# Attention by column halves: values by head, broadcast denominators, division ahead of one projection per pair

## The chip, the cores and the metric

One Trainium2 chip, all eight cores, each with one batch element. The metric is the device time of the slowest core, in microseconds; before the change it is 253.17 us (median of 3 runs, 253.15 to 253.57).

## The reference

Per batch element: cross-attention of 256 queries (width 128) to 1601 context rows (width 128) with 16 heads of 64, and then a mixture of experts. With LN the layer norm:

```
q = LN(x) Wq + bq;  k = ctx Wk + bk;  v = ctx Wv + bv
P = softmax(q k^T / 8)            # per head, over 1601 keys
x = x + tanh(g_xattn) * ( sum over heads of (P v) Wo[h] + bo )
x = x + tanh(g_ffn) * ( expert_shared(LN(x)) + sum over the top 2 of 7 experts )
```

The change lies in the attention alone.

## The kernel before, in words

The heads go in eight pairs, j = 0 to 7 (`NP`). The keys go in seven units per pair, u = 0 to 6 (`UNITS`): six of two key tiles (256 keys) and one of 65 keys. Below, "phase u" of pair j is one pass of the inner loop, the same on each engine.

All is written out by hand: each engine has its own program, in order, and semaphores are the only link. In phase u of pair j:

- **PE (TensorE)**: `scores(j, u)` (L987 spreads the negated row maxima, L993 adds K Q in three passes); `maxima(j+1, u+1)` (L963, a coarse product that gives the next pair's row maxima); `keys` of a next pair in phases 0, 1, 3 and 5 (L897); in phase 2 `sum_probabilities(j-1)` (L1022) and `project(j-1)` (L1031); `queries(j+2)` in phase 4 (L897); `transpose_maxima` in phase 6; `values` for the next quad of heads in some phases (L897, in phases 3, 4 and 6 of pairs 0 to 5, and in phase 1 of the even ones); last `weighted_values(j, u-1)` (L1011).
- **ACT (ScalarE)**: exponentials (L484), the high parts of keys and queries (L464, L459), copies of the values (L470), in phase 0 the copy of the previous pair's O out of PSUM (`copy_o`, L489), and in some phases an expert's weights (L496).
- **VectorE (DVE)**: `unit_maximum` (L622), the low parts of keys (L615) and queries, in phase 2 `denominators(j-1)` (L640, L644) and `accumulate(j-1)` (L654), in some phases the low part of an expert's weights (L670). For the last pair it also adds the probabilities (L679 to L691).
- **POOL (GpSimd)**: `add_probabilities`, the elementwise sum of the unit's probabilities into `den` for pairs 0 to 6 (L395, L398, L401), and `fold_probabilities` (L406).

**Denominators before.** `den` [128 keys, 2 heads, 256 queries] is the stationary operand of four matmuls (two heads, two query tiles) against two columns of ones. The result is a column per head and query tile; VectorE takes the reciprocal of 128x4 numbers, scales them by tanh(g), and each is a per-partition factor in `accumulate`, after the projection.

**Weighted values before.** L1011 has 64 stationary columns, so it fills one half of the array's columns. For each head the two key tiles go to different halves ("side"), so PV [128, 512] holds a partial sum of even and one of odd tiles for each head. `project` multiplies PV's copy by `wo2`, in which each head's Wo is held twice, once per half, and so adds the two partial sums: four matmuls per pair.

**Banks.** PSUM has five banks for scores and maxima (`R`), two for all small products (`W`), and one for PV. The banks of `W` are taken in turn in the order that `bank_order` writes out, from `small_jobs`. `w_for(job)` makes PE wait until the job two before it has been read (`freed_by`): keys by L615, values by ACT's L470, denominators by L640 (`den_read`), the projection by the last L654 (`acc_done`).

A matmul in fp32 (weighted values, denominators, projection) is two records in the trace; one in fp32r (scores, keys) is one.

**The end.** After the last pair: L691 (VectorE folds `den`), L1022, L640, L644, L1031 beside these, four L654; then 24 transposes that only keep PE's clock up (L1042), the layer norm's statistics on VectorE, and the transposes of xn (L1116) that start the experts.

## Time and profile before

| | us |
|---|---|
| median of 3 runs | 253.17 |
| profiled execution | 253.4 |
| its span, slowest core | 251.6 |
| spans of the eight cores | 249.2 to 251.6 |
| PE busy in it | 240.0 (95%) |
| VectorE busy | 174.4 (69%) |
| ACT busy | 129.1 (51%) |
| POOL busy | 128.8 (51%) |

The span is the time from the first to the last instruction of one core; the run's own time holds some 1.8 us more. An engine's busy time is the sum of stretches in which it has an instruction under way. In the timelines, a row is a run of like instructions on one engine: start, duration of the whole run, engine, line, what it writes and reads, shapes, how many; in brackets the idle time before it and what ended it. "PEld" is the weight load, which runs beside PE's matmuls.

### The profile page before, as it was taken

To read this page: it belongs to the slowest core of one execution; us is meant where nothing else is said; L and a number is where in the kernel's file an instruction comes from. 1 tells how busy PE (TensorE), PEld (TensorE's weight loads), DVE (VectorE), ACT (ScalarE), POOL (GpSimd) and SP (SyncE) were. 2 spreads that over 40 slices of the span, in tenths; PEclk is the share of its full clock that TensorE was granted. 3 is DMA by queue.
4 is the path that set the end of the run, shared out by engine and by line. 5 is a ranking of instruction groups with operands and counts; after the bars stand their busy time and mean duration, and the time that the engine had idled before them with its cause. 6 is when DMAs were issued, how large, how long until landed. Compare 5 with 4: busy or idle time off the path is not lost.

```text
span 251.6 us, 5536 instructions; the slowest of 8 cores (249.2 to 251.6 us)
## 1 busy us (share of the span) xinstructions
PE 240.0 (95%) x2099; PEld 185.3 (74%) x2099; DVE 174.4 (69%) x340; ACT 129.1 (51%) x258; POOL 128.8 (51%) x92
## 2 busy tenths in 40 slices
PE   4978899999999999999999999999999998999994
PEld 4847677767776877777677776877676765899994
DVE  2388375356748696889597959896894166559875
ACT  2342475446354646664765566455634534066663
POOL 4496017689877465765757475667659400100000
PEclk9995999999999999999999999999999999799999
DMA  5990000000007003030311032000000000000000
GB/s 161 207 200 5 3 1 3 0 4 0 4 0 173 1 3 86 7 84 0 86 42 47 4 86 66 22 3 0 3 0 3 0 4 0 3 0 1 3 0 23
DMA packets 11369, 8.41 MB, mean 33 GB/s; under 512 B 1534, under 2 KB 10960, under 8 KB 11344
## 3 DMA queue, kind: packets, MB, share of 16 engines
q1 hardware_dynamic: 11024, 7.92, 13.3%
q8 instruction: 18, 0.29, 0.5%
q10 hardware_dynamic: 320, 0.14, 0.2%
q14 instruction: 7, 0.06, 0.1%
HBM read 7.92 MB, written 0.13 MB: 32 GB/s over the span
## 4 chain that ended last, share of the span: by engine, by line
PE 91%; DVE 5%; ACT 1%; DMA 1%; issue 1%; POOL 0%; DVEq 0%; ACTq 0%
PE PV L1011 20%; PE W L897 19%; PE R L993 14%; PE R L987 9%; PE R L1137 6%; PE R L963 5%; PE W L1031 3%; PE W L1022 3%; PE PV L1042 2%; PE PV L1169 2%; PE W L1169 1%; PE W L972 1%; DMA x<-in_x 1%; DVE cmax L622 1%; PE W L1137 1%; DVE kT L615 1%
## 5 line engine op out<-in xcount | busy, mean ns | idle before, releaser
L484 ACT ACTIVATE probs<-R 128x512 f32<-128x512 f32 (+1 forms) x112 | 57.3, 564 | 76.9 <-PE R L993 65.5
L622 DVE TENSOR_REDUCE cmax<-R 128x2 f32<-128x512 f32 (+1 forms) x112 | 65.4, 627 | 28.3 <-PE R L963 28.3
L398 POOL TENSOR_TENSOR den<-den,probs 128x1024 f32<-128x1024 f32 x28 | 66.6, 2377 | 33.2 <-ACT probs L484 32.3
L1011 PE MATMUL PV<-probs,vs 128*64 128x256 f32 (+1 forms) x416 | 57.0, 393 | 0.1
L993 PE MATMUL R<-qT,kT 64*128 64x256 f32 (+1 forms) x624 | 45.8, 276 | 0.0
L993 PEld LDWEIGHTS R<-qT,kT 64*128 64x128 f32 (+1 forms) x624 | 43.7, 181 | 2.0
L1011 PEld LDWEIGHTS PV<-probs,vs 128*64 128x64 f32 (+1 forms) x416 | 25.0, 136 | 18.0 <-ACT probs L484 6.2
L395 POOL TENSOR_TENSOR den<-probs 128x1024 f32<-128x1024 f32 x7 | 16.6, 2371 | 27.8 <-ACT probs L484 27.8
L897 PE MATMUL W<-ctxT,wk_s 128*128 128x512 f32 (+1 forms) x96 | 27.9, 400 | 0.0
L615 DVE SCALAR_TENSOR_TENSOR kT<-W,bcol,kT 128x512 fp32r<-128x512 f32 (+1 forms) x32 | 20.2, 630 | 10.7 <-ACT kT L464 10.7
L897 PE MATMUL W<-wv_s,ctxT 128*128 128x256 f32 (+1 forms) x156 | 26.7, 308 | 0.3 <-ACT vs L470 0.3
L987 PE MATMUL R<-mrow,ones_r 64*128 64x512 f32 (+1 forms) x112 | 26.6, 470 | 0.4 <-issue 0.4
L987 PEld LDWEIGHTS R<-mrow,ones_r 64*128 64x128 f32 (+1 forms) x112 | 10.1, 175 | 21.8 <-issue 14.1
L963 PE MATMUL R<-kT,qT 64*128 64x256 f32 (+1 forms) x224 | 23.2, 285 | 2.2 <-DVE cmax L622 1.6
L897 PEld LDWEIGHTS W<-wv_s,ctxT 128*128 128x128 f32 (+1 forms) x156 | 21.8, 200 | 1.8 <-ACT vs L470 0.7
L470 ACT ACTIVATE vs<-W 128x512 f32<-128x512 f32 (+1 forms) x28 | 15.8, 566 | 12.2 <-PE W L897 11.9
L464 ACT ACTIVATE kT<-W,bcol 128x512 fp32r<-128x512 f32 (+1 forms) x32 | 19.1, 596 | 4.7 <-PE W L897 4.6
L963 PEld LDWEIGHTS R<-kT,qT 64*128 64x128 f32 x224 | 17.9, 191 | 3.8 <-DVE cmax L622 2.1
L897 PEld LDWEIGHTS W<-ctxT,wk_s 128*128 128x128 f32 x96 | 15.3, 193 | 4.6
L1137 PE MATMUL R<-xnT,w_spare 128*128 128x256 f32 (+1 forms) x102 | 13.2, 279 | 0.0
L670 DVE TENSOR_TENSOR w_spare<-w_raw,w_spare 128x960 fp32r<-128x960 f32 x7 | 13.1, 1874 | 0.0
L406 POOL TENSOR_TENSOR den<-den 128x512 f32<-128x512 f32 x7 | 12.8, 1831 | 0.5
(136 smaller groups left out, 287.8 us busy)
## 6 DMA issues: line engine op xcount, KB each, us to landing
w_raw<-in_L_ffn_routed_gate SPq DMA_DIRECT2D x7, 176.0 KB, 2.5
w_raw<-in_L_ffn_routed_up SPq DMA_DIRECT2D x7, 176.0 KB, 2.4
wo<-in_L_xattn_Wo SPq DMA_DIRECT2D x2, 512.0 KB, 11.8
w_raw<-in_L_ffn_routed_down SPq DMA_DIRECT2D x14, 64.0 KB, 2.4
ctx_raw<-in_ctx SPq DMA_DIRECT2D x3, 256.0 KB, 3.8
wq_raw<-in_L_xattn_Wq SPq DMA_DIRECT2D x1, 448.0 KB, 7.3
wk_raw<-in_L_xattn_Wk SPq DMA_DIRECT2D x1, 448.0 KB, 8.5
wv_raw<-in_L_xattn_Wv SPq DMA_DIRECT2D x1, 384.0 KB, 9.6
```

The lines of the kernel that those rows point to most:

```text
L395: pool.tensor_tensor(den[:, j % 2], probs[:, (U - 1) % RING], probs[:, U % RING], ALU.add).then_inc(den_added, 1)
L398: pool.tensor_tensor(den[:, j % 2], den[:, j % 2], probs[:, U % RING], ALU.add).then_inc(den_added, 1)
L464: act.activation(kT[:, j % 2, 0, at:at + n], w_bank(("K", j, c))[:, 0:n], ACT.Identity, bias=bcol[:, BK + j:BK + j + 1]).then_inc(k_hi, 1)
L484: act.activation(probs[0:n, U % RING, h, 0:m * SQ], r_bank(("S", j, u, h))[0:n, 0:m * SQ], ACT.Exp).then_inc(exp_done, 1)
L615: dve.scalar_tensor_tensor(kT[:, j % 2, 1, at:at + n], w_bank(("K", j, c))[:, 0:n], bcol[:, BK + j:BK + j + 1], kT[:, j % 2, 0, at:at + n] ...
L622: dve.tensor_reduce(cmax[:, j % 2, :, h, u], r_bank(("M", j, u, h)).rearrange("p (t k) -> p t k", t=QT)[:, :, 0:w], AX.X, ALU.max).then_in ...
L897: last = pe.matmul(o, stationary(s), moving(m), start=start and i == 0, stop=stop and i == 2)
L963: last = pe.matmul(banks[h][:, t * SQ:t * SQ + n], qT[rows, j % 3, 0, t * P:(t + 1) * P], kT[rows, j % 2, 0, at:at + n], start=True, stop= ...
L987: pe.matmul(banks[h][0:w, 0:m * SQ], ones_r[rows, 0:w], mrow[rows, j % 2, 0:m * SQ], start=True, stop=False, skip_group_check=True)
L993: last = pe.matmul(banks[h][0:w, i * SQ:(i + 1) * SQ], kT[rows, j % 2, s, at:at + w], qT[rows, j % 3, r, :], start=False, stop=(s, r) == P ...
L1011: last = pe.matmul(PV[side * DH:(side + 1) * DH, h * SQ:(h + 1) * SQ], vs[0:w, q % 2, kt, a, :], probs[0:w, U % RING, h, i * SQ:(i + 1) * ...
L1137: last = pe.matmul(o[0:n, :], expert(e)[:, s, part * HID + at:part * HID + at + n], xnT[:, m, :], start=(i == 0), stop=(i == 2))
```

## The change

Each head of a pair gets a column half of its own: head h's weighted values of all 13 key tiles are summed in PV[half h, 0:256]. The denominators come from a block of ones as the stationary operand (64 columns) against `den`, again one head per half, so each denominator lies in 64 partitions, in the layout of O. VectorE takes the reciprocal of 128x256 numbers, and `normalise_values` multiplies O by it and by tanh(g) ahead of the projection. `wo2` holds a pair's two heads one under the other, and `project` is two matmuls per pair; `accumulate` is one plain addition.

The order changes too. PE's `sum_probabilities(j-1)` stays in phase 2, behind the weighted values; VectorE's `normalise_values(j-1)` is in phase 3, behind the maxima and the keys; `project(j-1)` and `accumulate(j-1)` are in phase 4, and so is the projection's place in the order of W. For the last pair VectorE no longer adds the last unit nor folds: PE sums both halves of `den` and the last unit's probabilities by itself, and VectorE multiplies straight out of PSUM. The loads of bv and Wo follow the layout.

```diff
     if u == 2 and j:
-        jobs += [("den", j - 1), ("o", j - 1)]
+        jobs.append(("den", j - 1))
+    if u == 4 and j:
+        jobs.append(("o", j - 1))
     if u == 4 and j + 2 < NP:
...
     xnT = sb("xnT", [P, 2, SQ], F32R)
-    brow, bcol = sb("brow", [2 * H, P]), sb("bcol", [P, 2 * H])
+    brow, bcol = sb("brow", [NB, P]), sb("bcol", [P, NB])
     warm = sb("warm", [P, 1])
-    wo2 = sb("wo2", [P, H, D])
+    wo2 = sb("wo2", [P, NP, D])
     bo_row = sb("bo_row", [1, D])
...
     den = sb("den", [P, 2, 2, 2 * SQ], F32, attn_only)
-    drec, rden = sb("drec", [P, 2 * QT], F32, attn_only), sb("rden", [P, 2, 2 * QT], F32, attn_only)
+    rden = sb("rden", [P, SQ], F32, attn_only)
+    o_raw = sb("o_raw", [P, SQ], F32, attn_only)
     vs = sb("vs", [P, 2, KT, QH, DH], F32, attn_only)
-    o_sb = sb("o_sb", [P, 2, 2 * SQ], F32, attn_only)
+    o_sb = sb("o_sb", [P, 2, SQ], F32, attn_only)
     attn_only.close()
...
         if kind == "o":
-            return acc_done, 2 * QT * (key[1] + 1)
+            return acc_done, key[1] + 1
         if kind in ("q", "mT", "den"):
...
         for a in range(2):
-            sp.dma_start(wo2[a * DH:(a + 1) * DH, :, :], Wo.rearrange("h f d -> f h d")).then_inc(wo_loaded, 16)
+            sp.dma_start(wo2[a * DH:(a + 1) * DH, :, :], Wo.rearrange("(j a) f d -> a f j d", a=2)[a]).then_inc(wo_loaded, 16)
         sp.dma_start(bo_row[0:1, :], bo.rearrange("(a n) -> a n", a=1)).then_inc(bo_loaded, 16)
...
         def copy_o(j):
-            for s in range(2):
-                act.wait_ge(pv_done[s], NU * (j + 1))
-            act.activation(o_sb[:, j % 2, :], PV[:, :], ACT.Copy).then_inc(o_copied, 1)
+            for h in range(2):
+                act.wait_ge(pv_done[h], NU * (j + 1))
+            if j:
+                act.wait_ge(o_norm, j)
+            act.activation(o_raw[:, :], PV[:, 0:SQ], ACT.Copy).then_inc(o_copied, 1)
...
                     expert_hi(EXPERT_IN[(j, u)])
-        copy_o(NP - 1)
...
-        def denominators(j):
+        def normalise_values(j):
+
             dve.wait_ge(den_ps, j + 1)
-            dve.reciprocal(drec[:, :], w_bank(("den", j))[:, 0:2 * 2 * QT:2]).then_inc(den_read, 1)
-            dve.wait_ge(den_read, j + 1)
+            if j:
+                dve.wait_ge(o_norm, j)
+            dve.reciprocal(rden[:, :], w_bank(("den", j))[:, 0:SQ]).then_inc(den_read, 1)
+            if j == NP - 1:
+                for h in range(2):
+                    dve.wait_ge(pv_done[h], NU * (j + 1))
+            else:
+                dve.wait_ge(o_copied, j + 1)
             if j == 0:
                 dve.wait_ge(gate_done, 1)
-            dve.tensor_scalar(rden[:, j % 2, :], drec[:, :], tg[:, 0:1], None, ALU.mult).then_inc(rden_ready, 1)
+            if j >= 2:
+                dve.wait_ge(o_ps, j - 1)
+            dve.wait_ge(den_read, j + 1)
+            dve.scalar_tensor_tensor(o_sb[:, j % 2, :], PV[:, 0:SQ] if j == NP - 1 else o_raw[:, :], tg[:, 0:1], rden[:, :],
+                                     ALU.mult, ALU.mult).then_inc(o_norm, 1)
...
             dve.wait_ge(o_ps, j + 1)
-            dve.wait_ge(rden_ready, j + 1)
+            if j:
+                dve.wait_ge(acc_done, j)
             if j == 1:
                 dve.wait_ge(x1_ready, 1)
-            for i in range(2 * QT):
-                if 2 * QT * j + i >= QT:
-                    dve.wait_ge(acc_done, 2 * QT * j + i - QT + 1)
-                dve.scalar_tensor_tensor(x1[:, i % QT, :], w_bank(("o", j))[:, i * D:(i + 1) * D], rden[:, j % 2, i:i + 1], x1[:, i % QT, :],
-                                         ALU.mult, ALU.add).then_inc(acc_done, 1)
+            dve.tensor_tensor(x1[:, :, :], w_bank(("o", j))[:, 0:QT * D].rearrange("p (t d) -> p t d", t=QT), x1[:, :, :],
+                              ALU.add).then_inc(acc_done, 1)
...
             dve.wait_ge(crow_read, 1)
-            dve.wait_ge(acc_done, 2 * QT)
+            dve.wait_ge(acc_done, 1)
             dve.tensor_tensor(x1[:, :, :], x1[:, :, :], crow[:, :].unsqueeze(1).to_broadcast([P, QT, D]), ALU.add).then_inc(x1_ready, 1)
...
                 dve.tensor_tensor(den[:, j % 2], probs[:, (U - 1) % RING], probs[:, U % RING], ALU.add).then_inc(last_added, 1)
-            elif UNITS[u][1] == 2:
+            else:
                 dve.wait_ge(last_added, den_count(j, u) - 1)
                 dve.tensor_tensor(den[:, j % 2], den[:, j % 2], probs[:, U % RING], ALU.add).then_inc(last_added, 1)
-            else:
-                dve.wait_ge(last_added, den_count(j, u) - 1)
-                dve.tensor_tensor(den[0:KLAST, j % 2, :, 0:SQ], den[0:KLAST, j % 2, :, 0:SQ], probs[0:KLAST, U % RING, :, 0:SQ],
-                                  ALU.add).then_inc(last_added, 1)
-
-        def fold_last():
-            j = NP - 1
-            dve.wait_ge(last_added, den_count(j, NU - 1))
-            dve.tensor_tensor(den[:, j % 2, :, 0:SQ], den[:, j % 2, :, 0:SQ], den[:, j % 2, :, SQ:2 * SQ], ALU.add).then_inc(den_ready, 1)
...
                     keys_lo(*keys_in(j, u))
-                if u == 2 and j:
-                    denominators(j - 1)
+                if u == 3 and j:
+                    normalise_values(j - 1)
+                if u == 4 and j:
                     accumulate(j - 1)
...
                     expert_lo(EXPERT_LO_IN[(j, u)])
-        add_last_probabilities(NU - 1)
-        fold_last()
-        denominators(NP - 1)
+        normalise_values(NP - 1)
         accumulate(NP - 1)
...
-        statistics(((acc_done, 4 * NP - 1), (acc_done, 4 * NP)))
+        statistics(((acc_done, NP), (acc_done, NP)))
         normalise(1)
...
                 pe.wait_ge(o_copied, j)
-            for h in range(2):
-                a = 2 * (j % 2) + h
-                for i in range(m):
-                    kt, side = t0 + i, (t0 + i + h) % 2
-                    last = pe.matmul(PV[side * DH:(side + 1) * DH, h * SQ:(h + 1) * SQ], vs[0:w, q % 2, kt, a, :],
-                                     probs[0:w, U % RING, h, i * SQ:(i + 1) * SQ], start=(u == 0 and h == 0), stop=(kt >= KT - 2),
+            for i in range(m):
+                for h in range(2):
+                    last = pe.matmul(PV[half_rows(h), 0:SQ], vs[0:w, q % 2, t0 + i, 2 * (j % 2) + h, :],
+                                     probs[0:w, U % RING, h, i * SQ:(i + 1) * SQ], start=(t0 + i == 0), stop=(t0 + i == KT - 1),
                                      skip_group_check=True)
-                    if h == 1 or m == 1:
-                        last.then_inc(pv_done[side], 1)
+                    if i == m - 1:
+                        last.then_inc(pv_done[h], 1)
         def sum_probabilities(j):
+
             bank = w_for(("den", j))
             pe.wait_ge(den_ready, j + 1)
-            for i in range(2 * QT):
-                h, t = i // QT, i % QT
-                last = pe.matmul(bank[:, 2 * i:2 * i + 2], den[:, j % 2, h, t * P:(t + 1) * P], ones[:, 0:2], start=True, stop=True)
+            for h in range(2):
+                last = pe.matmul(bank[half_rows(h), 0:SQ], ones[:, 0:DH], den[:, j % 2, h, 0:SQ], start=True, stop=True, skip_group_check=True)
+            last.then_inc(den_ps, 1)
+
+        def sum_last_probabilities(bank):
+
+            j = NP - 1
+            pe.wait_ge(last_added, den_count(j, NU - 2))
+            for t in range(2):
+                for h in range(2):
+                    pe.matmul(bank[half_rows(h), 0:SQ], ones[:, 0:DH], den[:, j % 2, h, t * SQ:(t + 1) * SQ], start=(t == 0), stop=False,
+                              skip_group_check=True)
+
+        def sum_last_unit(bank):
+            j, U = NP - 1, NU * NP - 1
+            pe.wait_ge(exp_done, 2 * U + 2)
+            for h in range(2):
+                last = pe.matmul(bank[half_rows(h), 0:SQ], ones[0:KLAST, 0:DH], probs[0:KLAST, U % RING, h, 0:SQ], start=False, stop=True,
+                                 skip_group_check=True)
             last.then_inc(den_ps, 1)
...
             bank = w_for(("o", j))
-            pe.wait_ge(o_copied, j + 1)
+            pe.wait_ge(o_norm, j + 1)
             pe.wait_ge(wo_loaded, 32)
-            for i in range(2 * QT):
-                h = i // QT
-                last = pe.matmul(bank[:, i * D:(i + 1) * D], o_sb[:, j % 2, i * P:(i + 1) * P], wo2[:, 2 * j + h, :], start=True, stop=True)
+            for t in range(QT):
+                last = pe.matmul(bank[:, t * D:(t + 1) * D], o_sb[:, j % 2, t * P:(t + 1) * P], wo2[:, j, :], start=True, stop=True)
             last.then_inc(o_ps, 1)
...
                     keys(*keys_in(j, u))
-                if u == 2 and j:
-                    sum_probabilities(j - 1)
+                if u == 4 and j:
                     project(j - 1)
...
                     weighted_values(j - 1, NU - 1)
+                if u == 2 and j:
+                    sum_probabilities(j - 1)
+        bank = w_for(("den", NP - 1))
+        sum_last_probabilities(bank)
         weighted_values(NP - 1, NU - 1)
-        sum_probabilities(NP - 1)
+        sum_last_unit(bank)
         project(NP - 1)
...
             pe.wait_ge(wr_split, 1)
-            pe.wait_ge(acc_done, 4 * NP)
+            pe.wait_ge(acc_done, NP)
             for t in range(QT):
```

## Rows read from the trace of the kernel before

**Rows 1.** The page, the chain that ended last, by engine:
```profile
PE 91%; DVE 5%; ACT 1%; DMA 1%; issue 1%; POOL 0%; DVEq 0%; ACTq 0%
```

**Rows 2.** Busy time by stretch, the attention: PE, PEld, DVE, ACT, POOL, clock, DMA:
```profile
26.40:214.00 187.60, 185.06 (x1731) 135.08 (x1731) 132.81 (x223) 102.15 (x198) 112.06 (x58) 1.00 0.10 25
```

**Rows 3.** Timeline of pair 5, phases 2 and 3, all engines:
```profile
158.48 0.41 PE L963 MATMUL R<-kT,qT 64*128 64x256 f32 x4
...
158.82 1.05 PE L1022 MATMUL W<-ones,den 128*128 128x2 f32 x8
158.91 1.29 DVE L622 TENSOR_REDUCE cmax<-R 128x2 f32<-128x512 f32 x2 [0.90 <-PE R L963]
...
159.73 1.14 PE L1031 MATMUL W<-wo,o_sb 128*128 128x128 f32 x8
159.92 2.37 POOL L398 TENSOR_TENSOR den<-den,probs 128x1024 f32<-128x1024 f32 x1 [0.90 <-ACT probs L484]
...
160.33 1.98 DVE L644 TENSOR_SCALAR rden<-drec,tg 128x4 f32<-128x4 f32 x1
...
160.80 1.08 PE L1011 MATMUL PV<-probs,vs 128*64 128x256 f32 x8
...
161.81 0.50 PE L987 MATMUL R<-mrow,ones_r 64*128 64x512 f32 x2
...
162.40 1.12 DVE L654 SCALAR_TENSOR_TENSOR x<-W,rden,x 128x128 f32<-128x128 f32 x4
...
162.85 0.40 PE L963 MATMUL R<-kT,qT 64*128 64x256 f32 x4
...
163.18 0.52 PE L897 MATMUL W<-ctxT,wk_s 128*128 128x66 f32 x3
163.45 1.28 DVE L622 TENSOR_REDUCE cmax<-R 128x2 f32<-128x512 f32 x2
...
163.58 0.98 PE L897 MATMUL W<-wv_s,ctxT 128*128 128x256 f32 x6
...
164.64 0.28 DVE L615 SCALAR_TENSOR_TENSOR kT<-W,bcol,kT 128x66 fp32r<-128x66 f32 x1
```

**Rows 4.** Timeline, PE, the weighted values of a last unit (two matmuls):
```profile
153.58 0.65 PE L1011 MATMUL PV<-probs,vs 65*64 65x256 f32 x4
```

**Rows 5.** Lines L804, L774, L749 on VectorE: count, duration in ns, starts, shapes:
```profile
L804 DVE RECIPROCAL top<-top x1: 153/153/153, 230.2 to 230.2; 128x2 f32<-128x2 f32 x1
...
L774 DVE RECIPROCAL route<-route x1: 240/240/240, 224.6 to 224.6; 128x14 f32<-128x14 f32 x1
...
L749 DVE TENSOR_TENSOR xnT<-R,xnT x1: 424/424/424, 219.8 to 219.8; 128x256 fp32r<-128x256 f32 x1
```

**Rows 6.** Timeline of PE, pair 5, phase 4: maxima, queries, values:
```profile
166.56 0.39 PE L963 MATMUL R<-kT,qT 64*128 64x256 f32 x4
166.88 0.62 PE L897 MATMUL W<-xnT,wq_s 128*128 128x256 f32 x3
167.34 0.75 PE L897 MATMUL W<-wv_s,ctxT 128*128 128x256 f32 x5
```

**Rows 7.** The end of the attention: timeline, and busy time with the clock:
```profile
212.88 1.02 PE L1022 MATMUL W<-ones,den 128*128 128x2 f32 x8 [1.03 <-DVE den L691]
...
213.94 0.18 DVE L640 RECIPROCAL drec<-W 128x4 f32<-128x4 f32 x1 [1.21 <-PE W L1022]
...
215.33 3.85 PE L1042 MATMUL PV<-ident 128*128 128x128 f32 x24
215.57 1.13 DVE L654 SCALAR_TENSOR_TENSOR x<-W,rden,x 128x128 f32<-128x128 f32 x4 [1.19 <-PE W L1031]
...
214.10:217.40 3.30, 3.30 (x18) 3.30 (x17) 2.04 (x11) 0.00 (x0) 0.00 (x0) 0.50 0.00 0
```

**Rows 8.** Span and mean granted clock of two cores:
```profile
core 3: 249.2 us, clock 0.986
core 4: 251.6 us, clock 0.980
```

More of the change, by code:

```diff
@@ L48 @@
 BQ, BK, BV = 0, NP, 2 * NP
+NB = 3 * NP
 EXPERT_IN = {(j, u): 2 * (j - 2) + (u == 5) for j in range(2, 6) for u in (2, 5)}
@@ L214, in build @@
     pv_done = [sem(f"pv_done{s}") for s in range(2)]
-    den_added, last_added, den_ready, den_ps, den_read, rden_ready = (
-        sem(n) for n in ("den_added", "last_added", "den_ready", "den_ps", "den_read", "rden_ready"))
-    o_copied, o_ps, acc_done = sem("o_copied"), sem("o_ps"), sem("acc_done")
+    den_added, last_added, den_ready, den_ps, den_read = (
+        sem(n) for n in ("den_added", "last_added", "den_ready", "den_ps", "den_read"))
+    o_copied, o_norm, o_ps, acc_done = sem("o_copied"), sem("o_norm"), sem("o_ps"), sem("acc_done")
     gate_done, bvw_ready, crow_ps, crow_read, x1_ready = (sem(n) for n in ("gate_done", "bvw_ready", "crow_ps", "crow_read", "x1_ready"))
@@ L295, in _ @@
         load_ctx(0)
-        for a in range(2):
-            sp.dma_start(brow[2 * NP:2 * NP + H, a * DH:(a + 1) * DH], bv).then_inc(bias_loaded, 16)
+        sp.dma_start(brow[BV:NB, :], bv.rearrange("(j a) f -> j (a f)", a=2)).then_inc(bias_loaded, 16)
         load_ctx(1)
@@ L364, in value_bias_row @@
             pool.wait_ge(wv_split, 2)
-            for a in range(2):
-                rows, heads = slice(a * DH, (a + 1) * DH), slice(a * H // 2, (a + 1) * H // 2)
-                cols = slice(BV + heads.start, BV + heads.stop)
-                steps[0] += 1
-                pool.tensor_tensor(bvw[rows, :, :], wo2[rows, heads, :], bcol[rows, cols].unsqueeze(2).to_broadcast([DH, H // 2, D]),
-                                   ALU.mult).then_inc(pool_step, 1)
-                pool.wait_ge(pool_step, steps[0])
-            half = H // 4
+            steps[0] += 1
+            pool.tensor_tensor(bvw[:, :, :], wo2[:, :, :], bcol[:, BV:NB].unsqueeze(2).to_broadcast([P, NP, D]), ALU.mult).then_inc(pool_step, 1)
+            pool.wait_ge(pool_step, steps[0])
+            half = NP // 2
             while half:
@@ L447, in bias_columns @@
             act.activation(bcol[:, BQ:BK], bank[:, BQ:BK], ACT.Copy, scale=QSCALE).then_inc(bias_cols, 1)
-            act.activation(bcol[:, BK:2 * H], bank[:, BK:2 * H], ACT.Copy).then_inc(bias_cols, 1)
+            act.activation(bcol[:, BK:NB], bank[:, BK:NB], ACT.Copy).then_inc(bias_cols, 1)
             act.wait_ge(bias_cols, 2)
@@ L1052, in _ @@
         bank = r_for("bias")
-        pe.wait_ge(bias_loaded, 16 * 4)
-        pe.transpose(bank[:, 0:2 * H], brow[:, :], ident[0:2 * H, 0:2 * H]).then_inc(bias_ps, 1)
+        pe.wait_ge(bias_loaded, 16 * 3)
+        pe.transpose(bank[:, 0:NB], brow[:, :], ident[0:NB, 0:NB]).then_inc(bias_ps, 1)
         transpose_ctx(0)
```

## The prediction

> **What bounds the kernel now.** I read the page first. The chain that ended last is 91% PE, and its largest lines are PE lines of the attention [rows 1]. A window over the attention alone shows PE busy for 185.06 of 187.60 us at the full granted clock [rows 2]: there TensorE is the bound, and any idle time put into it is paid in full. Then I read the timeline of one pair of heads (pair 5, phases u=2 and u=3), to see which instruction starts when, and what it waits for.
>
> In phase 2, L1022 (four two-column products per pair, eight records) starts at 158.82 and L1031 at 159.73, and the weighted values L1011 follow at 160.80 [rows 3]. So denominators cost 0.91 us and the projection 1.07 us of PE per pair. Both go at the pace of their 128-wide weights: some 0.11 us a record. In phase 3, keys(6,3) start at 163.18, values start at 163.58 [rows 3], 0.06 us after VectorE's last L654 (162.40 + 1.12 = 163.52). That is no accident: W has two banks used in turn, and the values of phase 3 need the bank of the job two before them, which is now the projection's, freed by that L654. This wait costs nothing today, since keys fill the time until then. It is the place to look at.
>
> **The change part by part.**
>
> *PE, denominators.* Two matmuls of 64x256 side by side in the two column halves, behind weighted values of the same shape. Price: a unit's four matmuls show as 1.08 us [rows 3], the last unit's two as 0.65 us [rows 4]; the two added cost 0.43 us. The phase goes 158.82 + 1.01 (L1011's start to the next L987) + 0.43 = 160.26 for the next scores, instead of 161.81: -1.55 us per pair.
>
> *PE, projection.* Four records where there were eight, so 1.07 / 2 = 0.54 us, now in phase 4. PE work per pair falls by 1.0 us. This happens in seven pairs.
>
> *PE, weighted values.* The same 26 matmuls per pair of the same shape; only halves and columns are paired otherwise. Each unit takes 1.01 us from start to start, 0.15 more than twice the 0.43 of two matmuls; an order of halves could win or lose at most about that, +-7 us over 48 units. I take 0, because today's order of halves (0,1,1,0) also goes in pairs of different halves, and the new one (0,1,0,1) can do no more than that.
>
> *ACT.* The copy of O shrinks from 512 to 256 columns; ACT isn't the bound: 0. *POOL.* One multiply fewer in the bias row; POOL adds of phase 3 end well before they are needed: 0. *DMA.* The queue of SP issues one load of bv less, and its two Wo loads carry half; nothing waits for these in the stretch read: 0.
>
> *VectorE, reciprocal.* It grows from 128x4 to 128x256. No row has this size. Two rows give its slope: 153 ns at 2 elements, 240 ns at 14 [rows 5], so 87 / 12 = 7.25 ns per element. An ordinary tensor_tensor of 256 elements takes 424 ns in all [rows 5], under 1.7 ns per element. By the slope it takes 0.153 + 254 x 0.00725 = 2.0 us; by the ordinary row 0.42 us, the lower end. I take 2.0, because the two rows are the same operation; upper end 2.3, as the 153 ns may be a floor that hides part of the slope. By it the stall below would be up to 0.3 us longer in each of five pairs, 1.5 us in all.
>
> *Where the reciprocal stands.* This is the term that decides. In the new order of W, the jobs around phase 3 are den(j-1), K(j+1,3), V: the values of phase 3 now need the bank of **den**, which the reciprocal frees. But VectorE does its reciprocal in phase 3 behind the maxima (j+1,4) and the low part of the keys (j+1,3). With scores at 160.26 and today's spacings [rows 3]: maxima on PE 160.26 + 1.04 = 161.30, keys 161.63, values could start at 162.03. VectorE: the maxima begin 0.60 us after PE's (163.45 against 162.85), though in phase 2 they begin 0.43 us after (158.91 against 158.48), the difference being L654 in front; so 161.73 to 163.01. The low part of the keys (L615, 0.28) follows the maxima directly, as now (164.64, at L622's end), and ends at about 163.2. So the reciprocal runs from 163.2 to 165.2. PE's values then start at 165.3, not at 162.03: **a stall of 3.3 us** (1.7 us with the reciprocal at 0.42).
>
> *Phase 4.* The projection waits for the division, which with two SBUF operands may also wait for POOL, as L644 does now: its 1.98 us end at 162.31, where POOL's L398 ends at 162.29 [rows 3]. POOL's add of phase 3 would run from 162.7 to 165.1, so the division is done at about 165.8, and PE is at its projection at 168.6: no cost. The values of phase 4 need the bank of **o** (two before them, with the queries between), freed by the addition into x1. Maxima on PE at 168.3, on VectorE to 170.0, addition 0.42: 170.4. PE would be there at 168.3 + 0.32 + 0.54 + 0.46 = 169.6 [rows 6]. Stall 0.85 us.
>
> Per pair with values in both phases (pairs 1 to 5): -1.55 + 3.3 + 0.54 + 0.85 = +3.1 us, in all **+15.6**. Pair 6 has no values: there the projection waits for the division (maxima, keys, reciprocal and division end on VectorE about 5.5 us after the scores of phase 3; PE arrives 4.1 after): -1.55 + 0.54 + 1.4 = **+0.4**. In pair 7 PE saves the same 1.0 us and waits some 0.4 for the division, since VectorE has one addition of probabilities instead of maxima and keys ahead of it: **-0.6**.
>
> *The end.* Today L640 starts at 213.94 and L654 ends at 216.70 [rows 7]: 2.8 us. Afterwards the sums are ready about 0.4 us earlier, since PE takes all but the last unit's in time that is now idle (1.03 us ahead of L1022), and VectorE's last two additions go. But then come the reciprocal 2.0, the division 0.5, the projection 0.8 to 1.3 and the addition 0.4, one behind the other, 3.7 to 4.2 us, and the statistics no longer begin beside the last L654 (0.3). That is 4.0 + 0.3 - 0.4 - 2.8 = **+1.1**. The 24 transposes that keep PE warm (3.85 us [rows 7]) come after the projection, and would now hold up the transposes of xn: **+0.8**.
>
> *The clock.* The granted clock fell to half, 1.2 GHz, in the window 214.10 to 217.40 [rows 7], right after PE had idled for 1.03 us and run the two-column products. PE would now be idle for 3.3 us in each of five pairs, more than what went before that fall. If each brings one stretch at half clock, as long as that window (3.3 us) or a little longer, PE loses half of it: 1.7 us. Five make **+8.5**; lower end 0 (core 3 shows a mean clock of 0.986, core 4 0.980 [rows 8], so one core can go without a fall that another has), upper end 17, two stretches each.
>
> Sum: 15.6 + 0.4 - 0.6 + 1.1 + 0.8 + 8.5 = +25.8 us. The sum is made on the profiled execution: 253.4 us, a span of 251.6 and 1.8 around it, so 279.2; the median shown is 253.17, 0.2 less, so I say 279.0.
>
> **Rivals.**
> 1. *The stall is there, the clock stays up.* For it: core 3's row [rows 8]. Against it: the stall is three times the idle time that preceded the fall. 279.0 - 8.5 = 270.5 us.
> 2. *The reciprocal runs at an ordinary pace* (0.42 us). Then the stall in phase 3 is 1.7 us: the five pairs 5 x 1.5 = +7.5, pair 6 about 0, pair 7 -0.6, the end 1.1 - 1.6 + 0.4, and of the clock's fall 0 to 4: 260 us, 257 to 264. Against it: the slope of [rows 5]. For it: those shapes are tiny.
> 3. *Faster.* The values' bank binds at nothing, since reciprocal and maxima are done before PE arrives, and PE's shorter work stands alone: seven pairs at -1.0, the end -1: 245 us. It decides at one place, VectorE's phase 3: PE gains 1.0 us a pair, so the two stalls together have to stay below that, and the reciprocal would have to end by about 162.2. Against it: the maxima and keys that stand ahead of it in VectorE's order end at 163.2, whatever the reciprocal costs.
> 4. *Two slow stretches behind each stall*: 287 us.
>
> **How the numbers follow.** Forecast (stall with the clock falling, 273 to 284) 0.63; rival 1 0.15; rival 2 0.09; rival 3 0.03; rival 4 0.10. The predicted time is the first. The range leaves out rival 2, rival 3 and part of 4: 267 to 287. Slower 0.95, faster 0.03, same 0.02 (a difference of 0.2% is about what a measurement of this kernel can tell from no change).
>
> **What the profile of the changed kernel would show.** L640's line (reciprocal) with about 2.0 us each, eight times. PE idle before the values of phase 3, in five pairs, some 3.3 us each, released by VectorE's reciprocal; before those of phase 4 some 0.9 us, released by the addition. In pair 6 the idle time is at the projection. PE busy of denominators and projection together about 1 us a pair, not 2. The clock line with several digits under 9 between the 5th and the 30th slice. I'm wrong if the reciprocal takes under 1 us, if PE's idle time lies elsewhere, or if the clock stays at full through the attention.

## The result, and the profile after

The changed kernel takes 278.06 us (median of 4 runs, 278.00 to 278.22), the kernel before on the same chip 253.37: a ratio of 1.097, with an interval of 1.096 to 1.099. The profiled execution has a span of 276.3 us on its slowest core (core 4), against 251.6. In some executions the cores of one die show a lower clock than the others and run some per cent longer (one of 282 us in experiment 1, for instance); the ratios leave these out.

The page of the changed kernel: busy time of PE, its weight loads (PEld), VectorE, ACT and POOL, and PE's granted clock in 40 slices, in tenths of full speed:

```profile
PE 245.7 (89%) x2043; PEld 185.2 (67%) x2043; DVE 165.0 (60%) x314; ACT 127.8 (46%) x257; POOL 126.7 (46%) x91
...
PEclk9975999999799959997999689998999999889999
```

PE has 56 records fewer, and yet is busy longer: 245.7 us and not 240.0. The clock digits say why. Between the 10th and the 30th slice there are five dips, where the kernel before had none in the attention. And PE waits. The waits of its weight loads (total us, times, longest):

```profile
PEld W L896 <- DVE rden L643: 14.5, 5, 2.9
...
PEld W L896 <- DVE x L663: 4.2, 5, 0.9
```

L896 is the projection of keys, queries and values (L897 before), L643 the reciprocal, L663 the addition into x1. Five waits of 2.9 us for the one (2.8 for the matmuls themselves), five of up to 0.9 for the other, both before `values`. The timeline of pair 5 shows where these stand; the rows answer to [rows 3, 6]:

```profile
178.15 1.08 PE L1008 MATMUL PV<-probs,vs 128*64 128x256 f32 x8
179.06 0.60 PE L1019 MATMUL W<-den,ones 128*64 128x256 f32 x4
179.60 0.50 PE L986 MATMUL R<-mrow,ones_r 64*128 64x512 f32 x2
...
180.97 0.52 PE L896 MATMUL W<-ctxT,wk_s 128*128 128x66 f32 x3
...
181.68 0.68 DVE L622 TENSOR_REDUCE cmax<-R 128x2 f32<-128x512 f32 x1
...
182.28 0.28 DVE L615 SCALAR_TENSOR_TENSOR kT<-W,bcol,kT 128x66 fp32r<-128x66 f32 x1
182.47 1.75 DVE L643 RECIPROCAL rden<-W 128x256 f32<-128x256 f32 x1
184.28 0.99 PE L896 MATMUL W<-wv_s,ctxT 128*128 128x256 f32 x6 [2.79 <-DVE rden L643]
184.36 0.49 DVE L654 SCALAR_TENSOR_TENSOR o_sb<-o_raw,tg,rden 128x256 f32<-128x256 f32 x1
...
185.19 1.97 PE L1008 MATMUL PV<-probs,vs 128*64 128x256 f32 x8
...
189.14 0.71 PE L1044 MATMUL W<-wo,o_sb 128*128 128x128 f32 x4
189.61 0.60 PE L896 MATMUL W<-xnT,wq_s 128*128 128x256 f32 x3
...
190.92 0.98 PE L896 MATMUL W<-wv_s,ctxT 128*128 128x256 f32 x6 [0.71 <-DVE x L663]
```

The denominators (L1019) are there from 179.06 on, but VectorE reads them at 182.47, behind the second half of the maxima and the keys, and 0.06 us after its end PE goes on. Then the weighted values take 1.97 us where the same eight records took 1.08 seven microseconds earlier: that is the clock. Busy time and granted clock (the value before the last two) in the five stretches:

```profile
69.00:72.50 3.50, 3.50 (x24) 2.39 (x24) 0.00 (x0) 0.56 (x1) 0.00 (x0) 0.52 0.02 5
96.40:103.30 6.90, 6.38 (x34) 4.70 (x35) 2.57 (x5) 1.30 (x3) 0.67 (x1) 0.51 0.28 81
127.20:130.60 3.40, 3.40 (x21) 2.16 (x22) 0.93 (x2) 0.60 (x1) 0.00 (x0) 0.50 0.41 118
154.40:161.30 6.90, 6.39 (x34) 4.71 (x35) 2.57 (x5) 1.31 (x3) 0.66 (x1) 0.51 0.27 78
185.20:188.60 3.40, 3.40 (x21) 2.17 (x22) 0.91 (x2) 0.60 (x1) 0.00 (x0) 0.50 0.00 0
```

One stretch at 1.2 GHz behind each stall, 24 us in all, each time with PE nearly always busy in it.

**Where the 24.7 us of span come from**, read from the starts of the scores in the two timelines of core 4. Pairs 1 to 5 together: +23.8. In pair 5, phase 2 goes from 4.37 to 2.82 us, phase 3 from 3.70 to 7.50, phase 4 from 3.65 to 5.75; the others stay. Pair 6: +0.1. Pair 7 to its last scores: -0.9. From there to the transposes of xn: 10.9 and not 9.3 us, +1.6. That is 24.6 of 24.7: ahead of pair 1 it is 0.1 less, behind the transposes of xn some 0.2 more.

### The profile page after: what moved, and what is told of

Same layout as the page of the kernel before. It is cut to its first block, busy times and chain, and to the rows that moved or that the text cites. A ratio compares the mean times of both kernels' runs of the same rounds, so it can differ in the third digit from the quotient of the medians.

```text
span 276.3 us, 5406 instructions; the slowest of 8 cores (271.8 to 276.3 us)
## 1 busy us (share of the span) xinstructions
PE 245.7 (89%) x2043; PEld 185.2 (67%) x2043; DVE 165.0 (60%) x314; ACT 127.8 (46%) x257; POOL 126.7 (46%) x91
## 4 chain that ended last, share of the span: by engine, by line
PE 82%; DVE 12%; issue 3%; DMA 1%; ACT 1%; POOL 0%; DVEq 0%
PE PV L1008 20%; PE W L896 17%; PE R L992 14%; PE R L986 9%; DVE cmax L622 5%; PE R L1153 5%; PE R L962 5%; DVE rden L643 4%; PE PV L1055 2%; DVE kT L615 2%; PE PV L1185 2%; PE W L1185 1%; PE W L1019 1%; PE W L971 1%; DMA x<-in_x 1%
## 5 line engine op out<-in xcount | busy, mean ns | idle before, releaser
L1008 PE MATMUL PV<-probs,vs 128*64 128x256 f32 (+1 forms) x416 | 61.4, 416 | 0.0
L992 PE MATMUL R<-qT,kT 64*128 64x256 f32 (+1 forms) x624 | 48.5, 288 | 0.0
L992 PEld LDWEIGHTS R<-qT,kT 64*128 64x128 f32 (+1 forms) x624 | 46.9, 194 | 2.3
L896 PE MATMUL W<-wv_s,ctxT 128*128 128x256 f32 (+1 forms) x156 | 29.3, 328 | 17.1 <-DVE rden L643 13.9
L1008 PEld LDWEIGHTS PV<-probs,vs 128*64 128x64 f32 (+1 forms) x416 | 26.3, 143 | 19.1 <-ACT probs L483 6.0
L896 PEld LDWEIGHTS W<-wv_s,ctxT 128*128 128x128 f32 (+1 forms) x156 | 23.6, 216 | 20.3 <-DVE rden L643 14.5
L986 PE MATMUL R<-mrow,ones_r 64*128 64x512 f32 (+1 forms) x112 | 28.1, 498 | 0.1
L896 PE MATMUL W<-ctxT,wk_s 128*128 128x512 f32 (+1 forms) x96 | 27.3, 394 | 0.0
L962 PE MATMUL R<-kT,qT 64*128 64x256 f32 (+1 forms) x224 | 23.8, 291 | 2.1 <-DVE cmax L622 1.6
L962 PEld LDWEIGHTS R<-kT,qT 64*128 64x128 f32 x224 | 18.6, 198 | 3.8 <-DVE cmax L622 2.1
L896 PEld LDWEIGHTS W<-ctxT,wk_s 128*128 128x128 f32 x96 | 15.2, 192 | 4.5
L643 DVE RECIPROCAL rden<-W 128x256 f32<-128x256 f32 x8 | 14.0, 1750 | 2.1 <-PE W L1035 2.1
```

The source lines that it names most:

```text
L643: dve.reciprocal(rden[:, :], w_bank(("den", j))[:, 0:SQ]).then_inc(den_read, 1)
L896: last = pe.matmul(o, stationary(s), moving(m), start=start and i == 0, stop=stop and i == 2)
L962: last = pe.matmul(banks[h][:, t * SQ:t * SQ + n], qT[rows, j % 3, 0, t * P:(t + 1) * P], kT[rows, j % 2, 0, at:at + n], start=True, stop= ...
L986: pe.matmul(banks[h][0:w, 0:m * SQ], ones_r[rows, 0:w], mrow[rows, j % 2, 0:m * SQ], start=True, stop=False, skip_group_check=True)
L992: last = pe.matmul(banks[h][0:w, i * SQ:(i + 1) * SQ], kT[rows, j % 2, s, at:at + w], qT[rows, j % 3, r, :], start=False, stop=(s, r) == P ...
L1008: last = pe.matmul(PV[half_rows(h), 0:SQ], vs[0:w, q % 2, t0 + i, 2 * (j % 2) + h, :], probs[0:w, U % RING, h, i * SQ:(i + 1) * SQ], start ...
```

## The experiments

All times are set against the kernel before, run on the same chip; the ratio is given for that reason, and chips differ by about 1% (253 to 256 us for the kernel before).

**1. The reciprocal alone, moved to the head of phase 3.**

```diff
             for u in range(NU):
+                if u == 3 and j:
+                    reciprocals(j - 1)
                 if j == NP - 1 and u >= 2:
                     add_last_probabilities(u - 1)
```

`reciprocals` is the wait for the denominators and the reciprocal, taken out of `normalise_values`.

> VectorE takes the reciprocal at the head of phase 3, ahead of the maxima and the keys, and nothing else moves. Theory (the values' bank in phase 3 is held by the reciprocal, which stands behind 2.7 us of other VectorE work, and the clock falls behind that stall): PE's idle time before the values of phase 3 goes from 2.8 us to under 0.4 us in all five pairs, the clock stays at full from the start's ramp to the end of the attention, and the time falls by 5 x 2.5 us of stall and some 10 us of clock: 253 to 257 us. Rival (the reciprocal's length is what costs, wherever it stands): the time stays above 270 us, as the maxima then come 1.75 us late and PE waits for them instead.

Measured: ratio 1.032 (1.026 to 1.039), 262.7 us. Timeline of pair 5 on core 2:

```profile
164.74 1.76 DVE L642 RECIPROCAL rden<-W 128x256 f32<-128x256 f32 x1 [0.18 <-PE W L1023]
...
165.99 0.52 PE L900 MATMUL W<-ctxT,wk_s 128*128 128x66 f32 x3
166.41 1.22 DVE L622 TENSOR_REDUCE cmax<-R 128x2 f32<-128x512 f32 x2
166.55 0.98 PE L900 MATMUL W<-wv_s,ctxT 128*128 128x256 f32 x6
...
167.11 2.37 POOL L397 TENSOR_TENSOR den<-den,probs 128x1024 f32<-128x1024 f32 x1 [0.46 <-ACT probs L483]
...
167.74 2.02 DVE L655 SCALAR_TENSOR_TENSOR o_sb<-o_raw,tg,rden 128x256 f32<-128x256 f32 x1
...
169.69 1.15 DVE L680 TENSOR_TENSOR w_spare<-w_raw,w_spare 128x960 fp32r<-128x960 f32 x1
...
170.96 1.27 DVE L622 TENSOR_REDUCE cmax<-R 128x2 f32<-128x512 f32 x2
...
172.16 0.40 DVE L664 TENSOR_TENSOR x<-W,x 128x256 f32<-128x256 f32 x1
```

The reciprocal is as long as ever, and the values of phase 3 follow the keys at 166.55: the stall is gone, and two thirds of the loss with it. So its place behind the maxima and keys was needed for the stall; its length alone doesn't make it. That refutes the rival. But it isn't the 253 to 257 us that were expected, for two reasons.

The first is in the rows: the division, 0.49 us long in the changed kernel, takes 2.02, and it ends at 169.76, 0.3 us after POOL's addition (167.11 + 2.37 = 169.48). What stands behind it on VectorE is late, and PE waits for the addition into x1 ahead of the values of phase 4, up to 1.9 us in each of five pairs:

```profile
PEld W L900 <- DVE x L664: 8.4, 5, 1.9
```

In the changed kernel, the stall had hidden this: the division started at 184.36, when POOL's addition was all but over (it ended at 184.43).

The second is the clock, which was expected to stay at full. It did so in the attention of cores 0, 6 and 7; in the other five it fell in one to three stretches, with the same five waits in all. By the starts of the scores, pairs 1 to 5 take 124.6 us in cores 0, 6 and 7 and 126.1 to 129.2 in the others, against 120.5 in the kernel before. So of what is left in these pairs, 4.1 us are waits less the saved matmuls, and up to 4.6 more are the clock.

**2. A copy instead of the reciprocal.**

```diff
-            dve.reciprocal(rden[:, :], w_bank(("den", j))[:, 0:SQ]).then_inc(den_read, 1)
+            dve.tensor_copy(rden[:, :], w_bank(("den", j))[:, 0:SQ]).then_inc(den_read, 1)
```

> The 128x256 reciprocal is replaced by a copy of the same shape in the same place, so O is multiplied by the denominators and not divided. Theory: the copy takes about 0.4 us instead of 1.75, so each stall of phase 3 shrinks from 2.8 to about 1.5 us but stays, as 1.2 us of it come from the maxima and keys ahead. Five pairs save 6.8 us, the end 1.3, and the clock falls less often or not at all (another 5 to 12 us): 258 to 265 us. Rival (the reciprocal's length alone makes the stall): no idle time is left before the values, 251 to 254 us.

Measured: ratio 1.046 (1.042 to 1.050), 267.0 us. The copy takes 0.41 us and the stalls stay, at 1.5:

```profile
PEld W L896 <- DVE rden L643: 7.8, 5, 1.6
```

The size of the stall is as expected: what is left, 1.5 us, is the 1.1 us of maxima and keys, and the copy. The rival, for which no idle time would be left, is out. The time is above what was expected, 258 to 265 us, since the clock falls here too, in four or five stretches in every core, behind stalls of 1.5 us. Pairs 1 to 5 take 133.8 to 135.4 us by core. As an estimate, those of experiment 3 below (134.3, at full clock) less five times the 1.34 us that the copy is shorter would be 127.6: so the clock costs 6 to 8 us here.

**3. The stall left as it is, PE kept busy in it.**

```diff
                 if value_group(j, u):
+                    if u == 3 and j:
+                        fill(26)
                     values(*value_group(j, u))
```

`fill` issues 26 transposes of the identity into `PV[:, 256:384]`.

> The order is as in the changed kernel; PE runs 26 transposes of the identity (about 0.11 us each at full clock, 2.8 us in all) into an unused half of the PV bank right ahead of the values of phase 3, in the time in which it is now idle, so the stall stays and PE is busy in it. Theory (the clock's fall is a cost of its own): no stretch at half clock in the attention, the five stalls still wait for the reciprocal, and the time falls by about half of the 24 us that core 4 now spends at half clock, less what the slower PE hides: 265 to 269 us. Rival (PE's slower clock hides behind the other engines): 276 to 279 us.

The transposes go to the bank in which PV is being summed, and the sums come out wrong by that; the rest of PE's work and the waits are the same. In pair 5 of core 1 the transposes start at 172.73, the reciprocal ends at 175.63, and the values start at 175.68: they still wait for it. Measured: ratio 1.058 (1.053 to 1.063), 269.6 us. Busy time in 160 us of the attention, with the clock, first in this kernel, then in the changed one:

```profile
40.00:200.00 160.00, 156.40 (x1458) 115.23 (x1454) 100.76 (x169) 82.12 (x161) 98.20 (x52) 1.00 0.11 28
```

```profile
40.00:200.00 160.00, 142.88 (x1236) 101.55 (x1234) 93.29 (x158) 76.06 (x150) 91.73 (x49) 0.93 0.11 28
```

The clock stays at full in all eight cores until the end of the attention, and 1.097 goes to 1.058: **the clock's fall costs about 10 us of the 24.7** (0.039 x 253.4). The starts of the scores say the same: pairs 1 to 5 take 134.3 us in each core here, 144.3 in core 4 of the changed kernel. The other 14.7 are the waits and the longer end, less the saved matmuls.

**4. Also the projection behind the values of phase 4**, in the order of W too, on top of experiment 1. PE's program (the list of jobs and VectorE's program change in the same way):

```diff
-                if u == 4 and j:
-                    project(j - 1)
                 if u == 4 and j + 2 < NP:
                     queries(j + 2)
...
                 if value_group(j, u):
                     values(*value_group(j, u))
+                if u == 4 and j:
+                    project(j - 1)
```

> The reciprocal at the head of phase 3, and besides PE's projection behind the values of phase 4, in the order of W too, with VectorE's addition behind the low part of the queries. Theory (the values of phase 4 wait 0.7 us for the bank of the projection): that idle time goes in five pairs, 3 to 4 us below the kernel with the reciprocal moved alone, 250 to 253 us. Rival (the wait moves to another place): within 1 us of that kernel.

Measured: ratio 1.019 (1.015 to 1.022). The values no longer wait, but now the projection does, for the bank of the queries, which VectorE frees just as late: the wait moved, as the rival said, while the time fell by 1.4% all the same, more than the rival's 1 us.

```profile
PEld W L1048 <- DVE qT L609: 7.7, 5, 1.7
```

The starts of the scores tell the two apart. Pairs 1 to 5 take 123.6 us in every core, only 0.9 less than in the cores of experiment 1 whose clock stayed up: that much is the wait, and within the rival's 1 us. The rest fits the clock, which stays at full here in the attention of all eight cores, behind five waits of up to 1.7 us. Why it fell in experiment 1 and not here isn't shown.

**5. The division with an operand in PSUM**, on top of 4: the reciprocal is written back to the denominators' bank, and the division follows at once, so the bank is free only after the division. Two things change at a time, the operand and the place.

```diff
-            dve.reciprocal(rden[:, :], w_bank(("den", j))[:, 0:SQ]).then_inc(den_read, 1)
+            dve.reciprocal(w_bank(("den", j))[:, 0:SQ], w_bank(("den", j))[:, 0:SQ]).then_inc(den_read, 1)
```

> On top of the reciprocal at the head of phase 3 and the projection behind the values of phase 4: the reciprocal is written back into the bank of the denominators in PSUM, and the division follows it at once, ahead of the maxima; so the division has one operand in SBUF and one in PSUM. Theory (with both operands in SBUF the division, 2.0 us where it needs 0.49, waits for POOL's addition, and the 1.8 us of idle PE at the projection come from that): the division takes 0.5 us in every pair, the idle time at the projection goes, some 0.6 us of it comes back ahead of the values of phase 3, whose bank is now held until the division; net 5 x 1.1 us below the kernel before this edit, a ratio of 0.99 to 1.00 to the original. Rival (the 2.0 us have another cause, as a late copy of O): the division stays near 2 us and PE's idle time moves ahead of the values of phase 3, ratio 1.02 or more.

Measured: ratio 1.014 (1.010 to 1.019). The division's line:

```profile
L658 DVE SCALAR_TENSOR_TENSOR o_sb<-o_raw,tg,W x7: 479/479/481, 65.9 to 205.9; 128x256 f32<-128x256 f32 x7
```

It takes 0.48 us in all seven pairs; in experiment 1 the same operation with both operands in SBUF had a median of 2.01. That length is as the theory said, but most of these seven can't say why. In pairs 2 to 6 the division begins when POOL's addition is in its last 0.1 us, and in pair 7 POOL adds nothing, so the new place alone may be enough. Only pair 1 has the division fully or all but fully beside an addition, in every core; here core 4, where POOL ends at 66.38 and the division at 66.39:

```profile
64.01 2.37 POOL L397 TENSOR_TENSOR den<-den,probs 128x1024 f32<-128x1024 f32 x1
65.91 0.48 DVE L658 SCALAR_TENSOR_TENSOR o_sb<-o_raw,tg,W 128x256 f32<-128x256 f32 x1
```

With two operands in SBUF, the divisions of pairs 2 to 6 in experiment 1 end 0.28 us after POOL's addition, so this one would have ended at 66.66. The gain was smaller than expected, and the two ratios' intervals overlap: pairs 1 to 5 together are 0.3 us shorter than in experiment 4, pair 6 is 1.0 shorter. 0.7 us of stall came back ahead of the values, as expected, and at the projection 0.9 us stayed, which wasn't: the low part of the queries stands behind the maxima of phase 4, with or without POOL.

**6. The end cut by query tiles**, on top of 5: two reciprocals of 128 columns, with the division and projection of the first beside the second, and 12 of the transposes that keep PE busy ahead of the projection, with 16 and not 24 left behind it.

```diff
+            for t in range(QT):
+                cols = slice(t * P, (t + 1) * P)
+                dve.reciprocal(rden[:, cols], w_bank(("den", j))[:, cols]).then_inc(den_read, 1)
...
+                dve.scalar_tensor_tensor(o_sb[:, j % 2, cols], PV[:, cols], tg[:, 0:1], rden[:, cols],
+                                         ALU.mult, ALU.mult).then_inc(o_norm, 1)
...
+        for _ in range(WARM_BEFORE):
+            pe.transpose(R[:, 0, 0:P], ident[:, :], ident[:, :])
         project(NP - 1)
```

> The same, and the end of the last pair cut by query tiles: reciprocal and division of 128 columns, then of the other 128, the two projections in two banks, two additions; 12 transposes that keep PE busy go ahead of the projection, and 16 instead of 24 behind it. Theory (the end is a chain of one 1.75 us reciprocal, division, projection and addition on an idle PE, with PE's warm-up in the way afterwards): the second reciprocal hides the first tile's projection only in part, but the chain to the statistics shortens by 0.3 to 0.6 us and the transposes of xn start 1 to 1.5 us earlier against the end of the additions: 1.5 to 2 us below the kernel without it. Rival (two short reciprocals with their fixed cost make it no shorter): within 0.5 us.

Measured: ratio 1.004 (1.000 to 1.008), some 2.5 us below experiment 5. Timeline of core 7:

```profile
213.77 0.96 DVE L680 RECIPROCAL rden<-W 128x128 f32<-128x128 f32 x1 [2.13 <-PE W L1063]
...
215.13 0.95 DVE L680 RECIPROCAL rden<-W 128x128 f32<-128x128 f32 x1
...
217.04 0.29 DVE L692 TENSOR_TENSOR x<-R,x 128x128 f32<-128x128 f32 x1 [0.38 <-PE R L1075]
...
218.96 0.60 DVE L597 TENSOR_SCALAR xn<-x,meanvar,rstd 128x128 f32<-128x128 f32 x2 [0.82 <-POOL rstd L365]
219.46 0.49 PE L1165 MATMUL R<-ident,xn 128*128 128x128 f32 x2 [0.70 <-DVE xn L597]
```

From the first reciprocal to the transposes of xn it is 5.69 us; in the changed kernel it is 7.28 (236.24 to 243.52). 1.3 of these 1.6 us came from the warm-up that no longer stands in the way: PE now waits for xn, not the other way round. The chain to xn itself got 0.2 us shorter, less than the 0.3 to 0.6 expected. The other 0.9 of the 2.5 us isn't in these rows; the ratios' intervals, 0.4 to 0.5% to each side, are wide enough to hold it.

**7. The changed kernel again**, on the chip of experiments 5 and 6.

> The changed kernel as it is, on the chip of this call, as the yardstick for the other two: 1.09 to 1.10 times the original by either theory. The five stalls of 2.8 us ahead of the values of phase 3 are there in every core; how many stretches at half clock a core shows may differ.

Measured: ratio 1.100 (1.093 to 1.107). The same five waits of 2.9 us; here some cores have five dips of the clock with three long ones.

**8. All waits moved off**: reciprocal at the head of phase 3, into SBUF; division in phase 4, behind the queries; projection and addition in phase 5; the end as in experiment 6.

```diff
+                if u == 4 and j:
+                    normalise_values(j - 1)
+                if u == 5 and j:
+                    accumulate(j - 1)
...
-    if u == 4 and j:
+    if u == 5 and j:
         jobs.append(("o", j - 1))
```

> The reciprocal at the head of phase 3, into SBUF, so the bank of the denominators is free with it; the division in phase 4 behind the low part of the queries, where a wait for POOL holds nothing up; the projection and the addition in phase 5, behind the keys, in the order of W too; the end cut by tiles as before. Theory (all that the change lost in the pairs is waits for a bank of W and for POOL, and the matmuls it saves are real): PE waits under 0.3 us ahead of the values of phase 3 and not at all at the projection, so a pair of phases costs PE 1.0 us less than in the original; 5 x 1.3 us below the kernel with the cut end, a ratio of 0.975 to 0.985 to the original. Rival (some other cost of the change, as the matmuls by column halves, eats the saving): ratio 0.99 or more with no idle time of PE left to name.

Measured: ratio 0.990 (0.988 to 0.992), 250.7 us: **1.0% faster than the kernel before**. PE, pair 5:

```profile
158.09 0.60 PE L1045 MATMUL W<-den,ones 128*64 128x256 f32 x4
158.62 0.50 PE L1012 MATMUL R<-mrow,ones_r 64*128 64x512 f32 x2
...
159.99 0.52 PE L922 MATMUL W<-ctxT,wk_s 128*128 128x66 f32 x3
160.55 0.99 PE L922 MATMUL W<-wv_s,ctxT 128*128 128x256 f32 x6
...
162.48 0.50 PE L1012 MATMUL R<-mrow,ones_r 64*128 64x512 f32 x2
```

Phase 2 takes 2.82 us (4.37 before), phase 3 3.86 (3.70), phase 4 3.64 (3.65), phase 5 3.63 (3.19): together 1.0 us less per pair, what the matmul count said. The ratio is still above the 0.975 to 0.985 expected, at the 0.99 that the rival gave, but not for the rival's reason, since there is idle time of PE left to name: 1.5 us in pair 6, where phase 4 is short and the projection waits for a division that meets POOL, and 1.1 us in pair 1 at the product for the bias row.

**9. These two as well.** Pairs 6 and 7 divide in phase 3, the bias row's product goes to phase 6.

```diff
-                if u == 4 and j:
+                if u == (4 if j < NP - 2 else 3) and j:
                     normalise_values(j - 1)
...
-    if (j, u) == (1, 5):
+    if (j, u) == (1, 6):
         jobs.append("crow")
```

> As the kernel with the projection in phase 5, and two places more: in pairs 6 and 7 the division goes to phase 3, right behind the keys, and the product for the bias row goes from phase 5 to phase 6 of pair 1. Theory (pair 6's 1.8 us of idle PE is a division that waits for POOL's addition of phase 4, and pair 1's 1.4 us is PE waiting for the bank of the keys): both go, 2.5 to 3 us less, a ratio of 0.975 to 0.985 to the original. Rival (the division meets POOL's addition of phase 3 instead, and the maxima behind it come late): ratio 0.985 to 0.995.

Measured: ratio 0.980 (0.974 to 0.986), 249.6 us. In the attention PE has no wait left for W above 1.0 us. In pair 6 the division does meet POOL's addition, as the rival said, and takes 2.01 us, but nothing waits for it. In pair 1 part of the wait only moved: phase 5 is 1.6 us shorter than in experiment 8, phase 6 0.9 longer. Against the kernel before, by the starts of the scores in core 4 of each, pairs 1 to 5 take 4.3 us less, pair 6 1.0 less and pair 7, to its last scores, 1.1 less. This is the fastest version of the study.

## Why the prediction came out near, and which steps were off

The forecast was 279.0 us, in a range of 267 to 287; measured were 278.06. The mechanism was right, several sizes weren't, and they partly made up for each other. That the time is within 1 us is in part luck: in pairs 1 to 5 the terms without the clock were forecast 1.8 us too high, and the clock 1.5 us too low.

- *PE's work.* Phase 2 went from 4.37 to 2.82 us: -1.55, as forecast. The projection costs 0.47 and not 0.54: four records at the 0.11 to 0.12 us a record that the denominators showed, and not half of the old projection's 1.07.
- *The order of halves.* Taken at 0. Eight records of weighted values at full clock take 1.08 us before and after.
- *The reciprocal: mis-sized.* 2.0 us was forecast, 1.75 measured. The slope from 2 to 14 elements (7.25 ns) was too steep; from 2 elements to 256 it is (1.750 - 0.153) / 254 = 6.3 ns. The ordinary pace would have been 0.41 (experiment 2). The iterative divide that the Trainium skill names (VectorE: DVE Perf Modes, "First, the fixed hardware budget") fits the order of size, but the estimate worked out from its repeat count, 2.13 us, is too long: the measurement decides.
- *The stall in phase 3.* 2.8 us instead of 3.3, 0.25 of the difference from the reciprocal, 0.1 from counting the idle time from the end of the keys and not from where the values could start. Place and cause as forecast, in five pairs (experiment 1).
- *Phase 4.* 0.71 us in the timeline of pair 5, 0.85 forecast.
- *The clock: mis-sized.* Forecast 8.5 us, one stretch of 3.3 us for each stall. In core 4 two of five were twice as long, 24 us at half clock in all; experiment 3 puts their cost at about 10 us. Half of the time at half clock would be 12. Part of the difference may be the idle time inside the stretches, 0.5 us in each of the two long ones.
- *Pairs 1 to 5, sum*: +23.8 measured, 15.6 + 8.5 = 24.1 forecast. Without the clock they are +13.8, by experiment 3, for 15.6; the clock is 10.0 for 8.5. (The terms of a pair as they stand add up to 3.14, five pairs to 15.7; the 0.1 is rounding.)
- *Pair 6, pair 7*: +0.1 and -0.9, for +0.4 and -0.6.
- *The end*: +1.6 for 1.1 + 0.8. The transposes that keep PE warm end at 243.7 where xn is ready at 242.2, as forecast.
- *Rival 1* (clock stays up) is out, and *rival 2*, whose condition experiment 2 made, would have come out at 265 us, above its own 257 to 264: it priced the clock at 0 to 4 us, where stalls of 1.5 us made it fall four or five times in every core, for 6 to 8 us by the estimate above.
- *POOL beside the division.* Noted, and put at no cost: right for this order, in which the division takes 0.49 us. What it is worth once the stall is mended, 1.5 us more of the division in each of five pairs (experiment 1), the prediction didn't say.

That the small matmuls are worth their 1.0 us a pair was shown only by experiments 8 and 9: the idea of the change was sound, worth 2% in the best order tried (with the end cut by tiles), and the order it came in turned that into a loss of 10%.

## What to carry to other kernels

Where banks are taken in turn, a new job's reader is part of its cost: ask for each bank which instruction frees it, what stands ahead of that instruction on its engine, and which job comes two places later. A wait on the engine that sets the time is paid twice if its clock then falls. It can fall in some cores and not in others (experiment 1), so look at several before putting the whole loss down to one wait. After mending a stall, read the trace anew, since it may have hidden a second one.

## What the runs showed that was not expected

- VectorE's reciprocal in fp32 takes 1.75 us for 256 elements and 0.95 for 128, four times a copy of the same shape (0.41).
- A division with both operands in SBUF that starts early in one of POOL's additions (2.4 us long) ends 0.28 us after it: it lasts 2.0 us in pairs 2 to 6 of experiment 1, where it starts 0.6 us into the addition, and 1.41 in pairs 2 to 5 of experiment 8, where it starts 1.25 into it; where POOL is idle, in pair 7, it takes 0.47 to 0.48. With one operand in PSUM it takes 0.48 us beside an addition; that rests on pair 1 of experiment 5, the same in all eight cores.
- TensorE's clock fell behind nearly every stall of 1.5 us in experiment 2. It stayed at full in the attention of experiment 5, with waits of 0.7 and 0.9 us in each pair, but also in that of experiment 4, with five waits of up to 1.7 us; in experiment 1, with waits of up to 1.9 us, it fell in five cores and not in three. The length of a wait alone doesn't tell.
- In some runs the experts ran at a granted clock of 0.81, a third value, as here in core 4 of experiment 5; the same core in experiment 8 had 1.00. It comes and goes between kernels and cores and wasn't pursued. In the window of 25 us shown PE is busy for 24.19 us in the one and 24.99 in the other:

```profile
230.00:255.00 25.00, 24.19 (x181) 23.64 (x179) 19.54 (x58) 14.74 (x34) 0.00 (x0) 0.81 0.00 1
```

```profile
220.00:245.00 25.00, 24.99 (x211) 24.70 (x209) 21.73 (x65) 16.60 (x40) 0.00 (x0) 1.00 0.00 1
```

PE gets through 181 records in 25 us and not 211, so a ratio near 1 between two of these kernels may hold some of it.
